# Causal attention: the diagonal mask added by VectorE instead of by a TensorE matmul

## The edit

The identity matmul with the mask is left out of the diagonal scores. Instead, DVE adds the mask (now f32) to the first 128 columns of each head in the score's bank, in place, and signals `masked`, for which ACT waits in the diagonal scores. DVE's queue now follows ORDER for these additions and for its earlier work. The mask matmuls of the pieces (L2049) stay.

```diff
-        causalT = sb("t_causalT", [P, P], BF16)
+        causalT = sb("t_causalT", [P, P])
...
                 for k, h in enumerate(heads):
-                    last = nc.tensor.matmul(ps[:, 4 + n % 2, k * w:(k + 1) * w], ks[q % SLOTS][0:NRS, h, t * P:(t + 1) * P], qs[q % SLOTS][0:NRS, h, lo:lo + w],
-                                            start=True, stop=not diagonal(g))
-                    if diagonal(g):
-                        last = nc.tensor.matmul(ps[:, 4 + n % 2, k * w:k * w + P], identb[:, :], causalT[:, :], start=False, stop=True)
+                    last = nc.tensor.matmul(ps[:, 4 + n % 2, k * w:(k + 1) * w], ks[q % SLOTS][0:NRS, h, t * P:(t + 1) * P], qs[q % SLOTS][0:NRS, h, lo:lo + w], start=True, stop=True)
                 last.then_inc(scored.sem, 1)
...
-                act.wait_ge(scored.sem, n + 1)
+                if diagonal(g):
+                    act.wait_ge(masked.sem, MASKED[q, m] + 1)
+                else:
+                    act.wait_ge(scored.sem, n + 1)
...
-            for kind, q, n in FILLS:
-                if kind == "piece":
+            def mask(q, m):
+                g, heads = SCORES[m]
+                half, t = GROUPS[g]
+                w = HALF - span(half, t)
+                n = q * NSC + m
+                if n == 0:
+                    dve.wait_ge(masks.sem, 1)
+                dve.wait_ge(scored.sem, n + 1)
+                own = ps[:, 4 + n % 2, 0:len(heads) * w].rearrange("p (h n) -> p h n", h=len(heads))[:, :, 0:P]
+                nc.vector.tensor_tensor(own, own, causalT[:, :].unsqueeze(1).broadcast_to((P, len(heads), P)), ALU.add).then_inc(masked.sem, 1)
+            for _, _, kind, q, n in ORDER:
+                if kind == "score":
+                    if (q, n) in MASKED:
+                        mask(q, n)
+                elif kind == "mix":
+                    continue
+                elif kind == "piece":
                     maxima(q, n)
```

More of the change, by code:

```diff
@@ L1934, in causal_attention @@
     FILLS = {(kind, q, n): i for i, (kind, q, n) in enumerate((kind, q, n) for _, _, kind, q, n in ORDER if kind in ("piece", "turn_maxima", "turn_o"))}
+    MASKED = {(q, n): i for i, (q, n) in enumerate((q, n) for _, _, kind, q, n in ORDER if kind == "score" and diagonal(SCORES[n][0]))}
     MIXES = {(q, g): i for i, (q, g) in enumerate((q, n) for _, _, kind, q, n in ORDER if kind == "mix")}
@@ L1956, in causal_attention @@
         split, max_stored, lowered = sig("split"), sig("max_stored"), sig("lowered")
-        scored, exped, mixed, o_copied = (sig(n) for n in ("scored", "exped", "mixed", "o_copied"))
+        scored, masked, exped, mixed, o_copied = (sig(n) for n in ("scored", "masked", "exped", "mixed", "o_copied"))
         block = cx.enter_context(nc.Block())
```

## What the kernel has to compute

```python
def causal_sdpa(q, k, v):                      # 2 x 16 heads x 1024 x 16
    scores = jnp.einsum('bhqd,bhkd->bhqk', q, k) / jnp.sqrt(d)
    mask = jnp.tril(jnp.ones((T, T), dtype=bool))
    scores = jnp.where(mask, scores, -jnp.inf)
    attn = jax.nn.softmax(scores, axis=-1)
    return jnp.einsum('bhqk,bhkd->bhqd', attn, v)
```

## Baseline

| | |
|---|---|
| measured times | 1715.88 us median of 3 (1709.99 to 1716.1) |
| profiled execution | 1721.7 us, its span 1720.5 us |
| busy, whole span | PE 1510.4 us (88%), DVE 847.3 (49%), ACT 701.8 (41%) |
| exponentials of the causal stage (L2118) | x304, first and last start 711.4 and 978.1 us |
| their duration, min/median/max | 485/597/619 ns |
| from 720 to 978 us: busy | PE 243.43, DVE 155.26, ACT 167.32 us; granted clock 1.00 |
| longest waits there | DVE L2149 for PE L2049 58.0 us; PE's weight load L2077 for ACT L2118 57.3; ACT L2118 for PE L2080 48.6 and for PE L2077 33.4 |

### Profiler output for the unedited kernel

How to read it: one execution, slowest core, us unless ns; L and a number is a source line. 1 busy time by engine, 2 the same in 40 slices (tenths; PEclk the granted TensorE clock), 3 DMA queues, 4 the chain that set the end, 5 groups by cost and what they waited for, 6 DMA issues and landing times. The chain is left out here.

```text
span 1720.5 us, 28958 instructions
## 1 busy us (share of the span) xinstructions
PE 1510.4 (88%) x9966; PEld 1155.9 (67%) x9966; DVE 847.3 (49%) x2047; ACT 701.8 (41%) x1129; POOL 493.6 (29%) x502
## 2 busy tenths in 40 slices
PE   7788839999997798999999798997897599999993
PEld 4567838999997574344443265675675499999992
DVE  3758753444442675776676073554356343232332
ACT  2235414333332563266666532221464241444442
POOL 4477654222222124100000011112375333122222
PEclk9999968999999898699999999999899699999997
DMA  9691143222222969022530160000000222233234
GB/s 266 243 336 48 57 163 89 38 38 38 36 38 39 344 215 159 15 39 46 64 42 3 52 254 1 1 0 9 1 2 1 104 76 79 44 47 51 47 47 110
DMA packets 101605, 141.16 MB, mean 82 GB/s; under 512 B 11132, under 2 KB 89418, under 8 KB 99146
## 3 DMA queue, kind: packets, MB, share of 16 engines
q1 hardware_dynamic: 87162, 120.59, 24.8%
q0 software_dynamic: 14304, 18.75, 6.6%
HBM read 73.25 MB, written 66.06 MB: 81 GB/s over the span
## 5 line engine op out<-in xcount | busy, mean ns | idle before, releaser
L2586 PEld LDWEIGHTS ps<-m_rowsT,v_all 128*128 128x128 f32 x2496 | 291.8, 194 | 16.6 <-DVE m_rowsT L2702 10.2
L2586 PE MATMUL ps<-m_rowsT,v_all 128*128 128x128 f32 x2496 | 299.7, 279 | 3.5 <-DVE m_rowsT L2698 3.5
L2596 PE MATMUL ps<-experts_w,m_hid 128*128 (+1 forms) x1064 | 245.5, 380 | 2.1 <-DVE m_out L2735 1.3
L2521 POOL DMA_INDIRECT sums<-m_out,m_rows x78 | 121.1, 1552 | 412.3 <-DVE m_out L2735 220.1
L2118 ACT ACTIVATE experts_w<-ps 128x512 f32<-128x512 f32 (+1 forms) x304 | 167.7, 574 | 134.0 <-PE ps L2080 93.3
L2149 DVE TENSOR_REDUCE t_nm<-ps 128x1 f32<-128x1024 f32 (+7 forms) x176 | 177.4, 1028 | 70.3 <-PE ps L2049 68.6
L2596 PEld LDWEIGHTS ps<-experts_w,m_hid 128*128 128x128 f32 x1064 | 195.2, 191 | 25.2 <-issue 2.9
L2641 ACT ACTIVATE v_all<-experts_w 128x2048 f32 x78 | 148.3, 1903 | 22.6 <-DMA experts_w<-in_w_L 20.2
L2720 DVE TENSOR_TENSOR m_hid<-ps,m_gate 128x512 f32<-128x512 f32 x55 | 38.0, 691 | 191.6 <-ACT m_gate L2650 191.4
L2077 PE MATMUL ps<-experts_w 98*128 98x512 bf16 (+3 forms) x384 | 114.9, 334 | 6.4 <-ACT experts_w L2118 4.3
L2048 PE MATMUL ps<-experts_w 96*128 96x512 bf16 (+3 forms) x384 | 108.6, 363 | 8.5 <-POOLq L2000 4.2
(11 more groups left out here) (413 smaller groups left out, 2681.2 us busy)
## 6 DMA issues: line engine op xcount, KB each, us to landing
queue_rows<-zeros SPq DMA_DIRECT2D x16, 2080.0 KB, 18.6
experts_w<-in_w_L SPq DMA_DIRECT2D x8, 2048.0 KB, 14.1
experts_w<-in_w_L SPq DMA_DIRECT2D x9, 1536.0 KB, 14.6
m_rows<-queue_rows SPq DMA_DIRECT2D x78, 130.0 KB, 2.1
experts_w<-q_parts SPq DMA_DIRECT2D x48, 128.0 KB, 4.7
experts_w<-k_parts SPq DMA_DIRECT2D x48, 128.0 KB, 7.6
v_all<-sums SPq DMA_DIRECT2D x8, 512.0 KB, 6.5
q_parts<-d_part_q SPq DMA_DIRECT2D x4, 768.0 KB, 7.6
```

What stands on the lines that cost most here:

```text
L2521: pool.indirect_dma_start(sums, bass.IndirectOffsetOnAxis(ap=rows[:, r % NB, :].bitcast(U32)[:, D:D + 1], axis=0), out[:, (lead + r) % 3, ...
L2586: last = nc.tensor.matmul(ps[:, 2 + 2 * m + c // 4, (c % 4) * P:(c % 4 + 1) * P], entering, row, start=(k == 0), stop=(k == DC - 1))
L2596: last = nc.tensor.matmul(ps[:, 1, 0:D], hid[:, n % 2, c * P:(c + 1) * P], leaving, start=(c == 0), stop=(c == FC - 1))
```

## A guess before measuring

PE was taken as most loaded, but coupled with DVE and ACT; 2.4 us of DVE overload plus 2 to 3 us of queueing made about 5 us in seven quads, +36 us: 1752 us, 8 times in 10 between 1730 and 1778.

## Measured

Change in run time: +2.9%.

The changed kernel takes 1767.48 us (median of 4, 1762.26 to 1771.77) against 1715.99 us (median of 4): ratio 1.0293, 95% interval 1.0264 to 1.0321, so 51.5 us slower. The profiled execution spans 1761.0 us, 40.5 us more than before. The causal stage, from its first exponential to its last, went from 711.4-978.1 us (266.7 us) to 709.2-1020.3 us (311.1 us): 44.4 us more, so all of the growth is there.

The account below looks back on a forecast made before the run.

Parts of the forecast that it names:

- The removed matmuls: Causal stage, PE: 32 small mask matmuls a quad at 0.06 us each go, freeing only 1.9 us of PE a quad.
- The price of an addition: DVE, 22 additions a quad: 0.29, 0.43 and 0.69 us for 128, 256 and 512 elements, 7.8 us a quad.
- DVE's load: Diagonal scores at quad boundaries: DVE has 21.0 us of work in 18.6 us, 2.4 us over.
- the place in the queue: Each addition stands in DVE's queue behind a reduction of up to 1.2 us while ACT waits: 2 to 3 us a quad.
- The last quad: Last of eight quads in the causal stage: no maxima beside it, so it loses little.
- The strongest rival: DVE's idle time absorbs the additions, PE's 1.9 us a quad come off: about 1701 us; faster by over 0.5% had chance 0.04.

## Review

### Why the prediction was right, and what it missed

**What the change cost, in one line.** The kernel became 51.5 us slower (1716.0 to 1767.5 us) because ACT's exponential of every diagonal score now waits for an instruction in DVE's queue: for its turn, behind reductions of 0.7 to 1.2 us each, and then for the addition itself. With ACT waiting for the additions but the additions waiting for nothing, the kernel took 1760.9 us; with DVE waiting for PE's products and making additions of the same shape, but ACT waiting for none, 1706.1 us.

**The removed matmuls.** The prediction had them free 1.9 us of PE a quad (a quad is four heads, one of eight rounds of the stage), 15 us in all, and left that out of its sum without a reason. With no mask on the scores at all the kernel took 1704.1 us, 12.7 us under the one before in the same session. That gain is real and is swallowed; seen from there, the new way costs 63 us. (The kernel before took 1716.0, 1716.8 and 1718.9 us in the three sessions, so differences between runs of different sessions are good to some 3 us.)

**The price of an addition.** Forecast 0.29, 0.43 and 0.69 us, measured 293, 425 and 695 ns. The Trainium skill (VectorE: DVE Perf Modes, the section on the TRN2 errata) gives (N + 151) / 0.96 ns for an fp32 tensor_tensor addition, measured there at 512 and 2048 elements; the trace agrees, for 128 elements that is 291 ns against 293, for 512 it is 691 against 695.

**The step that failed: DVE's load.** The prediction took DVE's work in the stretches of diagonal scores to be 2.4 us a quad more than fits, and made that about half of its 5 us a quad. With additions of the same shape at the same places in DVE's queue (all but those of the last quad), waited for by nobody, the kernel took 1706.6 us: 2.5 us for all of them, within the spread of the runs. When only DVE waited it was busy 28.9 of 32.9 us in an inner quad, against 32.6 us for a quad without mask. The additions went into DVE's gaps: the time it stood waiting for PE's pieces (the products that it reduces) fell from 52.2 to 25.3 us, and PE's weight loads for the pieces waited no longer for the maxima, 15.5 us against 17.3 us without additions, from 712 to 990 us.

**The term that was left out: the addition's own time between product and exponential.** The prediction counted the length of the additions only as load on DVE. It is also a stage that every diagonal score passes while ACT and PE wait. Added up from the records of the changed kernel, the diagonal exponentials of an inner quad start 11.8 to 12.6 us later than product and ACT allow; during 5.3 to 5.6 us of this the addition itself runs. With additions of one column (158 ns each instead of 293 to 695 ns) this fell to 2.4 us, and an inner quad at full clock from 39.3 to 37.4-37.8 us, the kernel from 1767.5 to 1751.0 us. By that ratio, an estimate, the additions' own time costs about 3 us a quad.

**The term that held: the place in the queue.** The prediction said that each addition stands behind a reduction of up to 1.2 us while ACT and the bank wait, and put it at 2 to 3 us a quad. For 5.4 to 5.9 us a quad ACT was held while DVE ran a reduction; by the same ratio that is about 3 us of time, at the upper end of the forecast.

**Why the number came out near.** At full clock an inner quad grew by 5.1 us (34.2 to 39.3 us), where 5 us was forecast, but of other parts: a load that was not there (2.4 us) stood in for the addition's own time (about 3 us), and against the whole stood the gain from the matmuls (1.6 us) that the forecast had left out. That agreement is luck. The 51.5 us are more than the 36 us forecast mainly because the clock fell in most quads (about 1 us for each short stretch at half clock, of which the stage had seven and the last was twice as long: an estimate of 8 us) and because the last quad lost 4 us and not little. So 1767.5 us lies above the forecast of 1752 us, inside the range of 1730 to 1778.

**How the wait reaches PE.** In the changed kernel a product ended at 869.37 us; DVE's reduction ran until 870.1 us, the addition from 870.01 to 870.30 us, the exponential from 870.34 to 870.94 us, and PE, which needed its bank, made its next product at 870.99 us after 1.01 us without a matmul. Before, ACT waited only for PE; now it can be no further than DVE has come in its list, and PE, with two banks, no further than ACT allows. The Trainium skill (DVE: scalar operands, raw-bit mode, write accounting and state across instructions, section 5) says that DVE's queue is one in-order queue; the trace agrees, since even an addition that waited for nothing kept ACT standing for 129.6 us.

**The last quad.** The prediction had it lose little, as it has no maxima beside it. It went from 29.0 to 33.0 us (27.8 us without any mask), partly at half clock (granted clock 0.90). There the detour itself shows: a product, an addition, an exponential, and only two banks. Where the additions did not wait for the product it took 30.4 us at a like clock (0.89), while inner quads stayed as slow as in the changed kernel (39.4 against 39.3 us). A third score bank brought the last quad to 30.1 us, and left the inner ones at 37.3 to 39.6 us where the kernel before had 34.2 us; the whole kernel took 1747.8 us. How much a third bank gives alone is open, since it was bought with a mix bank.

**The strongest rival.** The prediction's other side was DVE's idle time absorbing the additions, for 1701 us. As to load that is what happens (1706.6 us), but the real change also has the wait.

Not tried: the additions placed ahead of the reductions in DVE's order. By the estimate above they could win back about 3 us of a quad and not the additions' own time. Without any mask work on the scores the kernel is only 12.7 us faster than before, so it is not shown that they would beat the kernel before.

### What to carry to other kernels

Before moving a small step to an engine "with time to spare", look at what that engine does in one piece: here the consumer waited for 0.7 to 1.2 us reductions to reach a 0.3 us addition, then for the addition, and spare time (24% idle) did not help. Price separately the load, the wait of the engine that takes over (both near nothing here) and the wait of whoever consumes its result (55 us here, 1760.9 against 1706.1). Count the moved step's own length twice: as load on its new engine, and as time between producer and consumer. A matmul of 128 columns that costs PE 0.06 us (12.7 us for 256 of them) and stays in the same queue as its product can be far cheaper than a handover that leaves it.

### What the runs showed of the hardware

- The granted clock of PE was 1.00 in every quad of the kernel before from 746.2 us on; in the changed kernel it was 0.96 or 0.92 in four of the five quads from 748.3 to 950.7 us, that is, short stretches at 1.2 GHz instead of 2.4 GHz. The quad at 1.00 took 39.3 us, those at 0.96 40.2 to 40.5 us, the one at 0.92 41.9 us: about 1 us a quad of the loss is the clock's, and 5 us are there at full clock. Before the fall at 873.4 us PE had stood idle for the most part. Three stretches, the first two of the changed kernel just before and after a fall, the third the same place of the kernel before, where it did not fall:

```profile
870.00:873.00 3.00, 0.71 (x5) 0.50 (x6) 1.66 (x5) 2.06 (x4) 0.00 (x0) 1.00 1.12 143
874.00:876.00 2.00, 2.00 (x10) 0.30 (x10) 1.22 (x3) 0.49 (x1) 0.00 (x0) 0.50 1.09 131
...
816.10:819.10 3.00, 2.13 (x19) 1.18 (x21) 2.05 (x4) 1.90 (x5) 0.29 (x1) 1.00 1.10 173
```

  PE was busy for 0.71 of 3.00 us before the fall, and for 2.13 us in the kernel before. The share of a whole quad does not tell it: the last quad of before, busy for 23.9 of 29.0 us, had the clock at 1.00, and one of the changed kernel, busy for 34.0 of 40.5 us, at 0.96. The Trainium skill (TensorE: Matmul & The Clock Gate, Part 1) says that activity is what releases the throttle; the trace agrees: an inner quad without any mask, with PE busy for 31.1 of 32.6 us, had the clock at 1.00.
- An addition in place in PSUM and one from SBUF to SBUF of the same size took the same time to some 15 ns (median 299 ns against 282 ns), and one of a single column still took 158 ns: about half of the 293 ns of a 128-element addition did not shrink with its size.
